# Routed-expert tiles of a mixture-of-experts kernel laid out in half tiles of 64 tokens, each half on its own columns of the matmul array

### What does this kernel compute?

```python
x = x + _L0_xattn_ref(_layernorm(x), ctx_2048)      # quantized x against its quantized context
h = _layernorm(x).reshape(4096, 1024)
...                                                  # top 2 of 4 groups, then top 6 experts, weights
xs = jnp.repeat(h, 6, axis=0)[sort_idx]              # 24576 rows, sorted by expert
g = jax.lax.ragged_dot(xs, w_gate, group_sizes)      # 1024 -> 704
u = jax.lax.ragged_dot(xs, w_up, group_sizes)        # 1024 -> 704
d = jax.lax.ragged_dot(silu(g) * u, w_down, group_sizes)   # 704 -> 1024
out = x + sum_k(weight_k * d_k) + silu(h @ sw_gate) * (h @ sw_up) @ sw_down
```

### What does the change do?

Rows are laid out in lanes of 64. Each expert gets as many lanes as its rows need, at least 3, and a tile is two neighbouring lanes, of one expert or of two. Every matmul of 128 output rows becomes two of 64 (`tile_position` (0, 0) and (0, 64)), each lane with its own expert's weights; the first lane's buffer is an address from a register, the second's a branch between two copies. There is one place for turned rows and one for turned hidden values in place of two: the rows are turned in two halves (high, low), and gate and up run all products with the high half first, so that its place is free for the next tile while the low half is used. A finished tile is added to the output by two scatters, one a lane, the second after the first has landed.

```diff
-EXTRA = E - 1
-SLOT_TILES = FULL + EXTRA + 1
+LANES = 2
+LANE = P // LANES
+LANES_LEAST = 3
+BIG = FULL * P // T + 1
+SLOT_TILES = -(-(FULL * LANES + BIG - 1 + (E - BIG) * LANES_LEAST) // LANES)
...
             def gather_x(n, free):
+                r = n - N_R
                 if free:
-                    pool.wait_ge(xt_in, n * 16)
-                r = n - N_R
+                    for h in range(2):
+                        pool.wait_ge(xh_in[h], n * 16 - N_R * 16)
...
+            def list_y(r):
+
+                g.tensor_tensor(y_now[:, :], lists[:, ds(r, 1), 0:1].rearrange("p a c -> p (a c)").to_broadcast([P, LANES]),
+                                other_lane[:, :], ALU.add).then_inc(y_index, 1)
+
+            def add_y(r, lane):
+
+                if lane == 0:
+                    pool.wait_ge(y_index, r + 1)
+                    pool.wait_ge(d_free, r + (TT + 2))
+                else:
+                    pool.wait_ge(y_out, r * LANES * 16 + lane * 16)
                 pool.sem_inc(pool_turn, 1)
-                g.indirect_dma_start(out=o_rows, out_offset=bass.IndirectOffsetOnAxis(ap=y_now[:, 0:1], axis=0),
+                g.indirect_dma_start(out=o_rows, out_offset=bass.IndirectOffsetOnAxis(ap=y_now[:, lane:lane + 1], axis=0),
                                      in_=dout[:, :], in_offset=None, bounds_check=T - 1,
                                      oob_is_err=False, compute_op=ALU.add).then_inc(y_out, 16)
...
+                if not second:
+                    pool.wait_ge(y_out, n * LANES * 16 - (N_R + 1) * LANES * 16)
+                list_y(n - (N_R + 1))
                 hidden(n)
                 low_of_hidden(n)
-                if not second:
-                    pool.wait_ge(y_out, n * 16 - (N_R + 1) * 16)
-                add_y(n - (N_R + 1))
-                gather_x(n + 3, free=True)
+                gather_x(n + 2, free=True)
+                add_y(n - (N_R + 1), 0)
+                add_y(n - (N_R + 1), 1)
...
-            def gate_up(n, buf, u):
-                for k in range(KH):
-                    at = k * 2 * M
-                    ins = three([ps_gu_flat[:, a:b] for a, b in GU_CUTS], x_tiles[u][:, k, :],
-                                x_tiles[u][:, KH + k, :], [wts[:, buf, 0, at + a:at + b] for a, b in GU_CUTS],
-                                [wts[:, buf, 1, at + a:at + b] for a, b in GU_CUTS], k == 0, k == KH - 1)
+            def weights_of(buf, half, at, end):
+                if isinstance(buf, int):
+                    return wts[:, buf, half, at:end]
+                return wts[:, ds(buf, 1), half, at:end].rearrange("p b n -> p (b n)")
+
+            def lane_matmul(dst, left, right, lane, start, stop):
+                at, end = lane * LANE, (lane + 1) * LANE
+                return nc.tensor.matmul(dst[at:end], left[:, at:end], right, start=start, stop=stop,
+                                        tile_position=(0, at))
+
+            def three_lanes(dst, high, low, weights, first, last):
+
+                for a, (left, half) in enumerate(((high, 0), (high, 1), (low, 0))):
+                    for c in range(len(dst)):
+                        for lane in range(LANES):
+                            ins = lane_matmul(dst[c], left, weights[half * LANES + lane][c], lane, first and a == 0,
+                                              last and a == 2)
+                return ins
+
+            def gate_up(n, bufs):
+
+                outs = [ps_gu_flat[:, a:b] for a, b in GU_CUTS]
+                for x_half, halves in ((0, (0, 1)), (1, (0,))):
+                    if x_half == 1:
+                        ins.then_inc(xh_used, 1)
+                        pe.wait_ge(xh_in[1], n * 16 - (N_R * 16 - 16))
+                    for k in range(KH):
+                        at = k * 2 * M
+                        for half in halves:
+                            for c, (a, b) in enumerate(GU_CUTS):
+                                for lane in (range(LANES), reversed(range(LANES)))[x_half]:
+                                    ins = lane_matmul(outs[c], x_routed[:, x_half, k, :],
+                                                      weights_of(bufs[lane], half, at + a, at + b), lane,
+                                                      (x_half, k, half) == (0, 0, 0), (x_half, k) == (1, KH - 1))
                 ins.then_inc(gu_done, 1)
 
-            def down(n, buf, u):
+            def down(n, bufs):
                 outs = [ps_d[:, c, :] for c in range(2)]
 
-                def weights(half, k):
+                def weights(k):
                     at = GU + k * H
-                    return [wts[:, buf, half, at + c * 512:at + (c + 1) * 512] for c in range(2)]
+                    return [[weights_of(buf, half, at + c * 512, at + (c + 1) * 512) for c in range(2)]
+                            for half in range(2) for buf in bufs]
 
                 for k in range(KM - 1):
-                    three(outs, hT[:, u, k, :], hT[:, u, KM + k, :], weights(0, k), weights(1, k), k == 0, False)
-
+                    three_lanes(outs, hT_routed[:, k, :], hT_routed[:, KM + k, :], weights(k), k == 0, False)
+
+                right = weights(KM - 1)
                 for half in range(2):
                     for c in range(2):
-                        ins = nc.tensor.matmul(outs[c], hT[:, u, KM - 1, :], weights(half, KM - 1)[c], start=False,
-                                               stop=half == 1)
+                        for lane in range(LANES):
+                            ins = lane_matmul(outs[c], hT_routed[:, KM - 1, :], right[half * LANES + lane][c], lane, False,
+                                              half == 1)
                 ins.then_inc(down_done, 1)
...
-                entry = pe.value_load(tile_tab[0:1, ds(n - N_R, 1)], min_val=1, max_val=4 * BUF_UNIT - 1)
-                return entry & (BUF_UNIT - 1), (entry >> 6) & 1, (entry >> 7) & 1
-
-            def by_buffer(product, n, which, u):
-
-                if isinstance(which, int):
-                    product(n, which, u)
-                    return
-                with pe.If(which < 1):
-                    product(n, 0, u)
+                entry = pe.value_load(tile_tab[0:1, ds(n - N_R, 1)], min_val=1, max_val=16 * BUF_UNIT - 1)
+                bits = [(entry >> (6 + i)) & 1 for i in range(2 * LANES)]
+                return entry & (BUF_UNIT - 1), bits[:LANES], bits[LANES:]
+
+            def by_buffer(product, n, which):
+
+                left, right = which
+                with pe.If(right < 1):
+                    product(n, (left, 0))
                 with pe.Else():
-                    product(n, 1, u)
+                    product(n, (left, 1))
...
-            def tile(n, u, start=None):
-
-                ready, buf, buf_before = entry_of(n)
+            def tile(n, start=None):
+
+                ready, bufs, bufs_before = entry_of(n)
 
                 pe.wait_ge(weights_ready, ready)
-                pe.wait_ge(xt_in, n * 16 + 16)
+                pe.wait_ge(xh_in[0], n * 16 - (N_R * 16 - 16))
                 if start == 0:
                     pe.wait_ge(hid_done, n)
                 else:
                     pe.wait_ge(up_done, n - N_R)
                     pe.wait_ge(silu_done, n)
-                by_buffer(gate_up, n, buf, u)
+                by_buffer(gate_up, n, bufs)
                 pe.wait_ge(ht_in, n * 16)
                 if start == 0:
                     pe.wait_ge(comb_done, 2 * (TT - 1))
-                    down_b(n - 1, 1 - u)
+                    down_b(n - 1, 1)
                     return
                 if start == 1:
                     pe.wait_ge(comb_done, 2 * TT)
                 else:
                     pe.wait_ge(d_free, n - TT)
-                by_buffer(down, n - 1, buf_before, 1 - u)
+                by_buffer(down, n - 1, bufs_before)
...
-            def turn_x(n, u):
+            def turn_x(n, h):
                 act.wait_ge(xin_in, n * 16 - (N_R - 1) * 16)
                 act.sem_inc(act_turn, 1)
-                act.dma_start_transpose(x_tiles[u],
-                                        xin[:, :, :].rearrange("p a d -> p (a d)")).then_inc(xt_in, 16)
+                act.dma_start_transpose(x_tiles[0][:, h * KH:(h + 1) * KH, :],
+                                        xin_rows[:, h * H:(h + 1) * H]).then_inc(xh_in[h], 16)
...
-            def tile(n, u, store=True, first=False):
-
+                    for h in range(2):
+                        turn_x(n + 2, h)
+
+            def tile(n, store=True, first=False):
+
+                act.wait_ge(xh_used, n - (N_R - 1))
+                turn_x(n + 1, 0)
                 act.wait_ge(gu_done, n + 1)
+                turn_x(n + 1, 1)
                 silu(n)
                 take_up(n)
                 high_of_hidden(n)
-                turn_h(n, hT[:, u, :, :], M, n - 1)
-                turn_x(n + 2, u)
+                turn_h(n, hT_routed, M, n)
                 if store:
```

(134 more changed lines are left out.)

9 lines of the change are left out of this document (removed).

### What does the profiler show before the change?

The page is one execution under the profiler, slowest core; times in us unless marked ns, Lnnn a source line. Parts: engine busy times, 40 slices in busy tenths (PEclk is TensorE's granted clock), DMA queues, the critical chain, the costliest instruction groups (busy, mean ns, idle before and its releaser), DMA issues.

```text
span 6535.5 us, 88800 instructions
## 1 busy us (share of the span) xinstructions
PE 6329.5 (97%) x32166; PEld 3131.6 (48%) x32167; DVE 1905.9 (29%) x2640; ACT 1327.9 (20%) x1976; POOL 2199.6 (34%) x1972
## 2 busy tenths in 40 slices
PE   2999999999999999999999999999999999999998
PEld 1555544445554444444444444444444444444444
DVE  7888432211112222232222222232222322223220
ACT  3766521110001111111111111111111111111111
POOL 4444605731002333333333333333333333333332
PEclk9999999999999999999999999999999999999999
DMA  2555644544336565666666555676556665657653
GB/s 91 163 164 164 188 105 97 116 108 132 110 96 142 139 137 139 140 164 151 148 152 139 140 140 138 148 180 154 140 139 139 165 173 143 147 137 167 167 124 74
DMA packets 1092390, 915.00 MB, mean 140 GB/s; under 512 B 870128, under 2 KB 872432, under 8 KB 1092336
## 3 DMA queue, kind: packets, MB, share of 16 engines
q1 hardware_dynamic: 177920, 437.40, 20.3%
q10 hardware_dynamic: 838720, 241.77, 19.4%
q0 software_dynamic: 75696, 235.15, 16.9%
HBM read 514.16 MB, written 210.14 MB: 111 GB/s over the span
## 4 chain that ended last, share of the span: by engine, by line
PE 85%; DVE 4%; issue 3%; POOL 3%; DMA 2%; ACT 2%; ACTq 1%; DVEq 0%; SPq 0%; POOLq 0%
PE ps_gu L762 56%; PE ps_d L762 26%; PE ps_d L970 3%; DMA wts<-in_ctx 1%; POOL list_rows L658 1%; ACT wts L1118 1%; DMA rows_x<-dout 0%; ACTq L1155 0%; DVE amax L1381 0%; DVE xin L1405 0%; DVE wts L1484 0%; ACT L1138 0%; POOL wts L558 0%; DMA xT<-xin 0%; DVE max_rows L1385 0%
## 5 line engine op out<-in xcount | busy, mean ns | idle before, releaser
L762 PE MATMUL ps_gu<-wts,xT 128*128 128x512 f16 (+1 forms) x20304 | 3942.6, 355 | 16.1 <-ACT s_out L1162 6.7
L762 PEld LDWEIGHTS ps_gu<-wts,xT 128*128 128x128 f16 x20304 | 1989.3, 98 | 1933.4 <-issue 13.1
L762 PE MATMUL ps_d<-wts,hT 128*128 128x512 f16 x7968 | 1768.8, 380 | 20.7 <-ACT dout L1254 11.1
L1600 DVE TENSOR_SCALAR wts<-stage 128x1408 f16<-128x1408 f32 (+2 forms) x447 | 380.7, 852 | 3215.6 <-PE ps_d L970 3063.6
L762 PEld LDWEIGHTS ps_d<-wts,hT 128*128 128x128 f16 x7968 | 780.1, 98 | 951.8 <-issue 31.2
L699 POOL DMA_INDIRECT out<-dout,y_now x208 | 346.0, 1664 | 1346.8 <-DMA xT<-xin 675.4
L1234 ACT ACTIVATE sil<-ps_gu 128x704 f32<-128x704 f32 (+2 forms) x272 | 199.0, 732 | 2703.2 <-PE ps_gu L762 2703.2
L706 POOL TENSOR_TENSOR hid<-hid,sil 128x704 f32<-128x704 f32 x208 | 365.6, 1758 | 1122.3 <-ACT hid L1268 1122.0
L1602 DVE SCALAR_TENSOR_TENSOR wts<-stage,wts 128x1408 f16<-128x1408 f32 (+2 forms) x447 | 723.2, 1618 | 15.4
L1264 ACT ACTIVATE dout<-ps_d,lists 128x1024 f32<-128x1024 f32 x208 | 231.6, 1114 | 1399.6 <-issue 1389.1
L762 PE MATMUL ps_d<-wts,xin 128*128 128x512 f16 x1536 | 351.8, 383 | 13.7 <-issue 10.6
(11 more groups left out here) (165 smaller groups left out, 2401.3 us busy)
## 6 DMA issues: line engine op xcount, KB each, us to landing
stage<-in_L_ffn_w_down SPq DMA_DIRECT2D x384, 256.0 KB, 4.9
stage<-in_L_ffn_w_gate SPq DMA_DIRECT2D x256, 352.0 KB, 6.1
stage<-in_L_ffn_w_up SPq DMA_DIRECT2D x256, 352.0 KB, 7.5
wts<-in_x SPq DMA_DIRECT2D x64, 512.0 KB, 4.1
rows_x<-wts SPq DMA_DIRECT2D x64, 512.0 KB, 3.7
xT<-cols_x ACTq DMA_DIRECT2D x63, 512.0 KB, 3.7
wts<-in_ctx SPq DMA_DIRECT2D x32, 512.0 KB, 4.0
cols_x<-xT SPq DMA_DIRECT2D x32, 512.0 KB, 3.8
```

Source lines behind the costliest of these rows:

```text
L762: ins = nc.tensor.matmul(dst[c], left, right[c], start=(first and a == 0), stop=(last and a == 2))
L1600: v.tensor_scalar(high, raw, WSCALE, 1.0, ALU.mult, ALU.mult).then_inc(cast_done, 1)
```

### How fast was the old version?

| | before |
|---|---|
| median of 3 runs | 6544.43 us |
| the profiled execution: time, span | 6537.3 us, 6535.5 us |
| mean granted clock of TensorE (1 is full) | 0.993 |
| TensorE matmul (PE) busy | 6329.5 us, 97% |
| TensorE weight load (PEld) busy | 3131.6 us |
| GpSimd (POOL) busy | 2199.6 us |
| VectorE (DVE) busy | 1905.9 us |
| ScalarE (ACT) busy | 1327.9 us |
| PE share of the chain that ended last | 85% |

### What did the forecast say?

TensorE was taken to bound the routed stage, with matmuls back to back and 21.6 us a tile. 6544 - 173 (eight tiles saved) = 6371, plus 9 for lane starts and first tiles, gave 6380 us; range 6350 to 6600 us.

### What happened to the run time?

The kernel now needs 5.5% more time.

The changed kernel took 6897.98 us (median of 4 runs, 6895.72 to 6914.02) beside 6545.02 us before: 1.0549 times the time, 95% interval 1.0537 to 1.0562. It is slower by 353 us.

The account below looks back on a forecast made before the run.

Parts of the forecast that it names:

- Eight tiles saved, 173 us: Routed stage: lanes of 64 halve the waste, 208 tiles become 200, taking 8 x 21.6 us = 173 us off the path.
- the sum: Whole kernel: 6544 us less 173 us for eight saved tiles gives 6371 us, before 9 us is added.
- the 9 us that were added for lane starts and first tiles: Allowance on top of 6371 us for lane starts and the first tiles, giving 6380 us.
- A pair of lanes costs what one matmul did: TensorE, routed tiles: two lanes stream side by side; issuing a pair needs 111 ns, under down's 216 ns a matmul.
- The rival named as strongest, costlier pairs: TensorE: imperfect overlap or unhidden address arithmetic; 8 ns more a pair spends the gain, 20 ns gives 6800 us; slower overall 0.29.
- The single places should not bind: Turned operands: a high half has some 4.8 us plus 7.3 us to be turned in, against about 2 us a transpose.
- Two scatters in turn have most of a 21.6 us tile: Adding finished tiles to the output: two successive scatters have most of a 21.6 us tile available.

### Why was the prediction wrong?

It forecast 6380 us, faster; measured were 6898 us, slower by 5.5%. The main cause is that the change took the slack out of two loops that feed TensorE, and that TensorE then starves once for every expert, while the next expert's weights are loaded and converted: tiles of 28 to 38 us in place of 21.6 us stand there, and the tiles over 23 us exceed 21.6 us by 477 us in all, the rest by 45 us. With one scatter a tile in place of two the kernel took 6688 us (210 us less); with the pairs merged to full width as well, 6684 us; and with the rows turned into a second place, two tiles ahead, 6369 us (another 314 us). These three together undo the whole loss and leave only the eight saved tiles. They price the parts and are no finished kernels: with one scatter, a token in both lanes of a tile may lose an addition, and merged pairs give the first lane of a mixed tile the other expert's weights.

- **Eight tiles saved, 173 us: right.** The weighted eviction ran 200 times and not 208, and with the loops relieved the kernel took 6369 us, where the sum said 6371 us. No run shows the 9 us that were added for lane starts and first tiles.
- **A pair of lanes costs what one matmul did: right.** 72 pairs of gate and up took 14.28 us, and 72 matmuls 14.26 us. Merging the pairs, with one scatter in both kernels, changed 6688 to 6684 us, which is inside their spread. The Trainium skill, "TensorEngine Tiling (Array Packing)", section "Tiling Modes", says that different tiles of the array can load weights and multiply in parallel; by these runs it holds for two column halves with 512 and 384 columns each. The rival named as strongest, costlier pairs, was therefore the wrong one.
- **"The single places should not bind": the step that failed most.** It set the time from the moment a place is free (12 us) against a turn of about 2 us, as if the gathered rows were always there. The 2 us are a turn's time on ScalarE's queue; from issue to landing the kernel before already took 4.5 us (median), and beside one conversion of weights, in the kernel with one scatter, turns took 11.3 to 15.9 us. Nor are the gathered rows always there: with one place rows are turned one tile ahead, behind a gather that GpSimd issues only after the hidden values of the tile before and after the earlier turns have landed, and ScalarE holds the silu that those hidden values need behind the turns. That closes a loop: gather, turns, and then both their landing and silu and hidden values, next gather. In a calm tile of the changed kernel gather to turn is 5.1 us and the turns hold the queue for 3.8 us; beside a conversion, with one scatter a tile, it was 10.8 us and 6.9 us, and the loop 25.9 us against a tile of 21.6 us. Two places, turned two tiles ahead, are worth 314 us; the gathers still waited for turns then, up to 15.1 us at a time, but TensorE no longer waited for rows.
- **"Two scatters in turn have most of a 21.6 us tile": failed.** The loop also holds hidden values, their turn and the eviction. In a calm tile two scatters and the rest add up to 21.96 us, no slack at all, and at a conversion of weights one scatter took 11.4 us from issue to landing (4078.75 to 4090.12) where 6.3 us is the median. A scatter of 64 rows is also no shorter than one of 128: between 2500 and 4500 us their medians from issue to landing were 6.3 and 6.2 us. Moving only GpSimd's wait for it behind the hidden values left 6880 us, not clearly less, so it is the time of the second scatter and not the place of the wait.
- **Not in the sum: what a wait does to the clock.** With one scatter and one place TensorE waited 220 us for turned rows, but a tile took 23.33 us on average against 21.61 us with two places, 343 us over 199 tiles. What lies between is largely matmuls at half clock: after 4.3 us of idling the granted clock was 0.50 (1.2 of 2.4 GHz) for 5.5 us, and a product took 17.35 in place of 14.45 us. By the mean granted clocks of the two kernels, 0.977 over 6713 us and 0.993 over 6368 us, this is some 110 us, an estimate. The Trainium skill, "TensorE: Matmul & The Clock Gate", section "Loop structure matters more than you think", warns of loops in which matmuls wait for a DMA and then run at the low clock; this trace agrees. The mean granted clock of the whole kernel fell from 0.993 before to 0.971 with the change, and was 0.993 again with one scatter and two places.

The range failed because it priced only the calm tile. The trace of the kernel before has the other kind: its evictions stand 24 to 27 us apart once for each expert, and then closer, to catch up. That was the slack in use.

### What carries over to other kernels?

Before taking a buffer away, or putting a second transfer in turn, walk the whole loop from one issue of a transfer to its next, across every in-order queue that it passes, and compare it with the tile in the worst stretch (here the loading of the next expert's weights), not in the calm one. A place that is freed in time is no proof: what counts is how many tiles ahead its contents are asked for. And where doubling the instructions of a loop is the price, count the copies of its body.

### What did the hardware show beside this?

- Two matmuls of 64 output rows, on the two column halves, each with its own weights to stream, cost no more than one of 128 (14.28 us for 72 pairs, 14.26 us for 72 matmuls), though each load of the stationary operand is listed with 111 ns and not 98 ns.
- The kernel with a loop of 848 TensorE matmuls and their weight loads had 17.27 MB of instructions loaded in the run, against 0.48 to 0.56 MB for loops of 424, and TensorE waited some 930 us for issue. The kernel took 8038 us. That the loop's length is the reason was not tested apart from the pairs in it.
- A scatter that leaves half its 128 rows out of bounds lands no sooner than a full one (medians of 6.3 and 6.2 us).
- With one scatter and one place, beside one loading of weights, a turn of gathered rows landed 11.3 to 15.9 us after its issue, and in a calm tile of the same kernel 3.1 us.
